# Epsilon of four layer norms as a third triple of the aggregated statistics

## The edit

The statistics buffer of each block grows from six numbers (two triples, which `bn_stats` writes) to nine. The third triple is set once at the start, with two memsets on VectorE: zeros in its first two numbers and 128 times epsilon in its last. `bn_aggr` reads all nine. The addition of epsilon (16 instructions on VectorE), its buffer and its semaphores are gone, and GpSimd's root reads the variance as the aggregation left it. VectorE waits once for the memsets ahead of the first aggregation.

```diff
-        stats = sb("stats", [P, 4, BLK, 6])
+        stats = sb("stats", [P, 4, BLK, 9])
-        var_eps = sb("var_eps", [P, 4, BLK])
...
             def root(stage, i):
-                nc.gpsimd.tensor_tensor(rstd[:, stage, i:i + 1], var_eps[:, stage, i:i + 1], minus_half[:, :],
-                                        ALU.pow)._wait_ge(s_eps[stage], i + 1).then_inc(s_root[stage], 1)
+                nc.gpsimd.tensor_tensor(rstd[:, stage, i:i + 1], mv[:, stage, i, 1:2], minus_half[:, :],
+                                        ALU.pow)._wait_ge(s_aggr[stage], i + 1).then_inc(s_root[stage], 1)
...
             v.memset(us[:, :, 0:1], 1.0 / P ** 0.5).then_inc(s_vset, 1)
+            v.memset(stats[:, :, :, 6:8], 0.0).then_inc(s_vset, 1)
+            v.memset(stats[:, :, :, 8:9], P * EPS_LN).then_inc(s_vset, 1)
             v.memset(max_wide[:, :, :, :].rearrange("p q i c -> p (q i c)").bitcast(F32), 0.0).then_inc(s_vset, 1)
...
             def moments(stage, i):
-                v.bn_stats(stats[:, stage, i, :], BRANCH[stage][i][:, 0:P])._wait_ge(s_y[stage], i + 1).then_inc(s_stats[stage], 1)
+                v.bn_stats(stats[:, stage, i, 0:6], BRANCH[stage][i][:, 0:P])._wait_ge(s_y[stage], i + 1).then_inc(s_stats[stage], 1)
             def aggr(stage, i):
+                if (stage, i) == (0, 0):
+                    dve.wait_ge(s_vset, 5)
                 v.bn_aggr(mv[:, stage, i, :], stats[:, stage, i, :])._wait_ge(s_stats[stage], i + 1).then_inc(s_aggr[stage], 1)
-            def eps(stage, i):
-                v.tensor_scalar(var_eps[:, stage, i:i + 1], mv[:, stage, i, 1:2], EPS_LN, None, ALU.add)._wait_ge(s_aggr[stage], i + 1).then_inc(s_eps[stage], 1)
```

More of the change, by code:

```diff
@@ L291, in build_program @@
         s_aggr = [sem(f"norm_{k}_moments_ready") for k in range(4)]
-        s_eps = [sem(f"norm_{k}_variances_ready") for k in range(4)]
         s_root = [sem(f"norm_{k}_inverse_deviations_ready") for k in range(4)]
@@ L792, in _ @@
             last_ctx_recip(1); last_ctx_norm(1); copy_power(1); moments(0, 0); moments(0, 1); aggr(0, 0); aggr(0, 1)
-            eps(0, 0); eps(0, 1); copy_power(2); moments(0, 2); norm(0, 0); moments(0, 3); norm(0, 1); copy_t(0, 0)
-            aggr(0, 2); aggr(0, 3); eps(0, 2); copy_t(0, 1); copy_power(3); eps(0, 3); norm(0, 2); copy_b(0)
+            copy_power(2); moments(0, 2); norm(0, 0); moments(0, 3); norm(0, 1); copy_t(0, 0)
+            aggr(0, 2); aggr(0, 3); copy_t(0, 1); copy_power(3); norm(0, 2); copy_b(0)
@@ L795, in _ @@
             copy_b(1); norm(0, 3); copy_t(0, 2); copy_b(2); copy_t(0, 3); copy_b(3); moments(1, 0); aggr(1, 0)
-            eps(1, 0); norm(1, 0); moments(1, 1); aggr(1, 1); eps(1, 1); moments(1, 2); norm(1, 1); aggr(1, 2)
-            eps(1, 2); moments(1, 3); norm(1, 2); aggr(1, 3); eps(1, 3); add(0, 0); norm(1, 3); add(1, 0); add(0, 1)
+            norm(1, 0); moments(1, 1); aggr(1, 1); moments(1, 2); norm(1, 1); aggr(1, 2)
+            moments(1, 3); norm(1, 2); aggr(1, 3); add(0, 0); norm(1, 3); add(1, 0); add(0, 1)
@@ L798, in _ @@
             add(2, 0); add(1, 1); add(0, 2); add(3, 0); add(2, 1); add(0, 3); add(1, 2); add(4, 0); add(3, 1)
             add(1, 3); add(2, 2); add(5, 0); add(4, 1); add(2, 3); add(3, 2); add(6, 0); add(5, 1); add(3, 3)
-            add(4, 2); moments(2, 0); add(6, 1); aggr(2, 0); add(4, 3); add(5, 2); eps(2, 0); add(7, 1); add(5, 3)
-            add(6, 2); norm(2, 0); moments(2, 1); add(6, 3); add(7, 2); aggr(2, 1); eps(2, 1); add(7, 3); add(8, 2)
-            norm(2, 1); add(8, 3); moments(2, 2); aggr(2, 2); eps(2, 2); product(0); norm(2, 2); moments(2, 3)
@@ L803, in _ @@
-            aggr(2, 3); eps(2, 3); product(1); norm(2, 3); moments(3, 0); aggr(3, 0); eps(3, 0); norm(3, 0)
-            moments(3, 1); aggr(3, 1); eps(3, 1); product(2); norm(3, 1); product(3); moments(3, 2); aggr(3, 2)
-            eps(3, 2); moments(3, 3); aggr(3, 3); eps(3, 3); norm(3, 2); norm(3, 3)
+            add(4, 2); moments(2, 0); add(6, 1); aggr(2, 0); add(4, 3); add(5, 2); add(7, 1); add(5, 3)
+            add(6, 2); norm(2, 0); moments(2, 1); add(6, 3); add(7, 2); aggr(2, 1); add(7, 3); add(8, 2)
@@ L807, in _ @@
+            norm(2, 1); add(8, 3); moments(2, 2); aggr(2, 2); product(0); norm(2, 2); moments(2, 3)
+            aggr(2, 3); product(1); norm(2, 3); moments(3, 0); aggr(3, 0); norm(3, 0)
+            moments(3, 1); aggr(3, 1); product(2); norm(3, 1); product(3); moments(3, 2); aggr(3, 2)
+            moments(3, 3); aggr(3, 3); norm(3, 2); norm(3, 3)
         @block.tensor
```

## The program it belongs to

```python
def _layernorm(x, axis=-1, eps=1e-05):
    m = jnp.mean(x, axis=axis, keepdims=True)
    v = jnp.var(x, axis=axis, keepdims=True)
    return (x - m) / jnp.sqrt(v + eps)

# x: (8, 512, 128) float32
x = _layernorm(x + attention(x))          # 16 heads of 8, causal, latent keys and values of rank 32
x = _layernorm(x + low_rank_mlp(x))       # 128 -> 32 -> 512, gelu, -> 32 -> 128
x = _layernorm(x + recurrence(x))         # h_t = A h_(t-1) + B x_t, y_t = C h_t; A, B, C spectrally normalised
x = _layernorm(x + quantised_mlp(x))      # silu(x Wg) * (x Wu), Wd; integer weights of 384
```

## Where the time went without the edit

| | before |
|---|---|
| median of 3 runs | 100.14 us (99.96 to 100.28) |
| the profiled execution's own time | 100.14 us |
| its span on the slowest core | 98.6 us (97.4 to 98.6 over the 8 cores) |
| TensorE matmuls busy | 91.4 us (93%) |
| VectorE busy | 69.0 us (70%), 215 instructions |
| ScalarE busy | 52.7 us (53%) |
| GpSimd busy | 45.0 us (46%) |

### Profiler output for the unedited kernel

One profiled execution on the slowest core, in us unless ns is written; L12 is line 12 of the kernel. 1 busy time (PEld: TensorE's weight loads), 2 busy tenths in 40 slices (PEclk: granted clock), 3 DMA queues, 4 the chain that ended last, 5 costly groups with the idle time before them and its releaser, 6 DMA issues.

```text
span 98.6 us, 2428 instructions; the slowest of 8 cores (97.4 to 98.6 us)
## 1 busy us (share of the span) xinstructions
PE 91.4 (93%) x807; PEld 60.8 (62%) x807; DVE 69.0 (70%) x215; ACT 52.7 (53%) x124; POOL 45.0 (46%) x106
## 2 busy tenths in 40 slices
PE   4899899999999999999999799999999999999940
PEld 1332445476768245435345258788789999999940
DVE  3878789988739749989422234994547799886861
ACT  3147663583548727968979487137866800413200
POOL 6505991013897719998897700440242002233240
PEclk9999999999999579999999999999999999999997
DMA  0452765043000000000120000000000000000001
GB/s 0 153 137 82 123 90 75 9 121 125 5 0 8 0 2 4 7 2 0 51 38 0 0 0 0 7 0 0 0 0 0 10 0 0 0 0 7 27 27 53
DMA packets 2787, 2.86 MB, mean 29 GB/s; under 512 B 856, under 2 KB 2232, under 8 KB 2776
## 3 DMA queue, kind: packets, MB, share of 16 engines
q1 hardware_dynamic: 2344, 2.06, 9.1%
q0 software_dynamic: 288, 0.40, 2.0%
q10 hardware_dynamic: 144, 0.26, 0.7%
HBM read 1.64 MB, written 0.26 MB: 19 GB/s over the span
## 4 chain that ended last, share of the span: by engine, by line
PE 63%; POOL 18%; DVE 6%; issue 5%; DMA 3%; ACT 2%; POOLq 1%
POOL scales L470 7%; PE bank_s L1196 5%; POOL probs L487 5%; PE bank_s L1157 4%; POOL nrm L459 3%; PE bank_ctx L1022 3%; PE bank_misc L900 3%; DMA w<-w_in 3%; PE bank_s L822 3%; PE bank_s L1206 3%; PE bank_s L958 2%; PE bank_misc L1196 2%; PE bank_s L1113 2%; PE bank_misc L1142 2%; PE bank_s L1096 2%
## 5 line engine op out<-in xcount | busy, mean ns | idle before, releaser
L577 ACT ACTIVATE probs<-bank_s 128x512 f32<-128x512 f32 x40 | 21.7, 597 | 6.7 <-PE bank_s L1000 3.1
L496 POOL TENSOR_TENSOR rstd<-var_eps,minus_half 128x1 f32<-128x1 f32 x16 | 8.8, 551 | 31.0 <-DVE var_eps L755 30.8
L690 DVE TENSOR_REDUCE row_max<-bank_s 128x4 f32<-128x512 f32 x16 | 10.6, 686 | 2.4 <-PE bank_s L980 2.4
L1022 PE MATMUL bank_ctx<-probs,v_aug 128*9 128x512 f32 (+3 forms) x128 | 11.9, 462 | 0.0
L688 DVE TENSOR_REDUCE row_max<-bank_s 128x1 f32<-128x512 f32 x16 | 10.3, 683 | 1.3 <-PE bank_s L980 1.3
L758 DVE TENSOR_SCALAR xn<-bank_s,mv,rstd 128x128 f32<-128x128 f32 x16 | 6.5, 407 | 2.3 <-POOL rstd L496 2.2
L979 PE MATMUL bank_s<-causal_x,ident_x 64*128 64x256 bf16 (+1 forms) x40 | 8.0, 260 | 0.0
L487 POOL TENSOR_SCALAR_AFFINE_SELECT probs<-probs 128x512 f32<-128x512 f32 x12 | 7.5, 632 | 1.0 <-ACT probs L577 1.0
L470 POOL TENSOR_SCALAR scales<-scales,eps_scaled,nrm 3x1 f32<-3x1 f32 x20 | 6.7, 334 | 1.6
L749 DVE BATCH_NORM_STATS2 stats<-bank_s 128x6 f32<-128x128 f32 x16 | 4.7, 296 | 3.5 <-PE bank_s L1106 2.9
L608 ACT ACTIVATE hid<-bank_s,b 128x128 f32<-128x128 f32 x16 | 4.5, 376 | 4.8 <-PE bank_s L1157 4.8
(11 more groups left out here) (211 smaller groups left out, 231.7 us busy)
## 6 DMA issues: line engine op xcount, KB each, us to landing
wi<-wi_in SPq DMA_DIRECT2D x1, 576.0 KB, 5.4
wabc<-wabc_in SPq DMA_DIRECT2D x1, 384.0 KB, 3.3
qk<-parts SPq DMA_DIRECT2D x6, 64.0 KB
qk<-parts POOLq DMA_DIRECT2D x6, 64.0 KB, 4.2
xT<-xT_in ACTq DMA_DIRECT2D x1, 256.0 KB, 3.6
out<-xn SPq DMA_DIRECT2D x4, 64.0 KB, 1.5
qk<-max_rows SPq DMA_DIRECT2D x12, 2.0 KB
w<-w_in SPq DMA_DIRECT2D x1, 80.0 KB, 3.1
```

The costliest lines, as they stand in the source:

```text
L496: nc.gpsimd.tensor_tensor(rstd[:, stage, i:i + 1], var_eps[:, stage, i:i + 1], minus_half[:, :], ALU.pow)._wait_ge(s_eps[stage], i + 1).th ...
L577: nc.scalar.activation(prob_tile(n, kind, pp, u), bank_s2[:, k % 3, :], ACT.Exp, scale=SCALE)._wait_ge(s_s2, k + 1).then_inc(s_exp, 1)
L690: best = v.tensor_reduce(row_max[:, n, 0:THIRDS + 1, pp, u], scores.rearrange("p (t c) -> p t c", c=P), AX_X, ALU.max)
L1022: last = mm(bank_ctx[32 * h:32 * h + HD + 1, j * P:SEQ], v_aug[:, j, HPQ * n + h, :], prob_block(n, j, h), start=(j == 0), stop=(j == KEY_ ...
```

## Forecast, written ahead of the run

The prediction took TensorE as the bound between 64.3 and 94.2 us. Its terms, -0.18 -0.21 +0.05 +0.13 = -0.21 us, gave 99.93; with less waiting around transposes it put the likeliest at 99.88 us, range 99.5 to 100.3.

## Timing with the edit

The kernel needs nearly the same time, 0.41% less.

The kernel took 99.67 us (median of 9 runs, 99.43 to 99.93) against 100.11 us before (median of 9, 99.96 to 100.28). The ratio is 0.9959, with a 95% interval of 0.9944 to 0.9974: 0.41 us less, between 0.26 and 0.56. The profiled execution took 99.67 us; its slowest core spans 98.1 us (97.3 to 98.1 over the cores). Executions more than 1.5% above the fastest of their kernel, most of them with a core at a lower clock, are left out of all times and ratios here, and such cores out of the stretches.

A forecast was written before the change was run, and what follows sets the result against it.

The forecast's parts named there:

- Removed additions in layers 2 and 3 buy nothing: Between 64.3 and 94.2 us TensorE is the bound and VectorE has room to spare, so removing these additions saves nothing.
- First norm, 0.18 us saved from an unbroken run of VectorE work, while GpSimd's roots just keep pace: Behind the attention, 61.40 to 64.32, two additions take 0.19 us of VectorE's run; 0.18 us counted as saved.
- The prediction's case of a slower kernel: Front memsets cost 0.2 us each, first normalisation waits for GpSimd's root and saves nothing: 100.4 us; slower by over 0.3%: 0.13.
- Tail, 0.21 us less the longer aggregation: At the end, addition and hand-over take 0.20 to 0.23 us between aggregation and roots; all of it saved, 0.21 us.
- Longer aggregation, 0.05 us over three on the chain: Aggregation reads nine numbers instead of six, 0.01 to 0.03 us more each, three on the chain: 0.05 us added.
- Two memsets at the front cost 0.13 us and shift everything: New memsets ahead of zeroing max_wide, in VectorE's run to the key copy, cost 0.13 us.
- The half of the step on propagation: At the front, everything after the first scores is shifted by the two memsets' 0.13 us.
- A few tenths of a wait less around the transposes: Around the transposes of norms 1 and 2, less waiting may add to the gain; likeliest time put at 99.88, not 99.93.
- faster by over 0.3%: Outcome class for the whole kernel: time falls by more than 0.3%, chance 0.40.
- within 0.3%: Outcome class for the whole kernel: time stays within 0.3% of before, chance 0.47.

## Afterwards

### Why the prediction had the sign and the places, but sized the front wrong and took one path for another

The main cause of the 0.41 us is that the addition of epsilon left the chain at two places. From TensorE's first transpose back of the attention's last contexts to the transpose of the second block of the first norm the way got 0.17 us shorter (4.12 to 3.95), and from the last layer's third statistics to the last norm 0.18 us (2.04 to 1.86). With the additions put back in layers 1 and 4 alone, both went back to 4.12 and 2.04 us and the time to 1.001 of before (0.9985 to 1.0035). With them put back in layers 2 and 3 alone the ratio stayed at 0.9969 (0.9952 to 0.9987) and none of these ways moved by over 0.01 us.

- **Removed additions in layers 2 and 3 buy nothing** because TensorE has no wait between 64.3 and 94.2 us: right, and shown by putting them back.
- **First norm, 0.18 us saved from an unbroken run of VectorE work, while GpSimd's roots just keep pace:** measured 0.17, but the path was another, and that the size fits is partly luck. The roots did not keep pace. In the kernel before, the first norm waited for the first root. These are the rows of GpSimd and VectorE before (start, us, engine, line; the two roots share a row, and the first takes 0.57 us of it and ends at 63.29):

```profile
62.72 1.10 POOL L496 TENSOR_TENSOR rstd<-var_eps,minus_half 128x1 f32<-128x1 f32 x2 [6.25 <-DVE var_eps L755]
63.02 0.29 DVE L749 BATCH_NORM_STATS2 stats<-bank_s 128x6 f32<-128x128 f32 x1
63.32 0.41 DVE L758 TENSOR_SCALAR xn<-bank_s,mv,rstd 128x128 f32<-128x128 f32 x1
63.65 0.29 DVE L749 BATCH_NORM_STATS2 stats<-bank_s 128x6 f32<-128x128 f32 x1
63.86 0.41 DVE L758 TENSOR_SCALAR xn<-bank_s,mv,rstd 128x128 f32<-128x128 f32 x1
```

  and after, where the first root ends at 63.00:

```profile
62.43 1.10 POOL L494 TENSOR_TENSOR rstd<-mv,minus_half 128x1 f32<-128x1 f32 x2 [6.08 <-DVE mv L755]
62.85 0.29 DVE L749 BATCH_NORM_STATS2 stats<-bank_s 128x6 f32<-128x128 f32 x1
63.06 0.40 DVE L758 TENSOR_SCALAR xn<-bank_s,mv,rstd 128x128 f32<-128x128 f32 x1
```

  A norm that waits for nothing starts 0.21 us behind the statistics ahead of it (63.65 to 63.86, and 62.85 to 63.06). The first norm before started 0.30 us behind them, 0.03 us behind the end of its root. So about 0.10 of the 0.17 us is that wait, which vanished because the root no longer stands behind an addition and starts 0.17 us earlier in the stretch. Another 0.06 us is VectorE's own run, in which the copy of a matrix power starts that much earlier; the rest is 0.01 us here and there. VectorE gained no more than 0.06 us because the copy now waits for TensorE's product of that power, which ends at 62.49, 0.03 us ahead of it. All this is alike on the eight cores and returned with the additions of layers 1 and 4; neither half was taken away alone. Leaving the third triple out as well gave nothing more there. The prediction's case of a slower kernel had the norm wait for GpSimd's root "so that nothing is saved there": it did wait, and just that wait was saved.
- **Tail, 0.21 us less the longer aggregation:** measured 0.18. All of a VectorE instruction counted, with its hand-over, because a serial chain of statistics, aggregation, addition, root and norm stands there with nothing beside it. The chain before has the aggregation there as

```profile
94.55 0.19 DVE mv L752
```

  so from its end at 94.74 to the root at 95.00 it was 0.26 us, and not the 0.20 to 0.23 of the prediction, of which 0.07 us stayed (94.43 to 94.50 after). Thus 0.19 us went, less 0.01 for the longer aggregation.
- **Longer aggregation, 0.05 us over three on the chain:** mis-sized. It takes 189 ns with nine numbers and 175 with six, and shows once, at the end, with 0.01 to 0.02 us. At the first norm the wait for TensorE hides it.
- **Two memsets at the front cost 0.13 us and shift everything:** this is the step that failed. They cost 0.06 us on VectorE's way to the zeroing of the next buffer, and 0.00 us at the first score matmul, which starts 1.45 us behind the memset of v_aug (the preset ahead of them) with the two memsets and without. The durations of rows overlap, and the trace before shows it one row ahead of those that I read:

```profile
9.96 0.11 DVE L664 MEMSET v_aug<- 128x64 f32 x1
```

  That memset took 0.11 us by its row, and the next one began 0.06 us behind its start. The rows of the two new ones are 0.09 and 0.07 us; sixteen more such memsets took 0.51 us together, 0.03 each. The Trainium skill, "Perfetto Trace Analysis", section "Optimizing Scalar/DVE Operations", says that the profiled latency of such an instruction is about twice the time it holds the engine, as the acknowledgement of its write overlaps with the next. Halving the two rows by that rule gives an estimate of 0.08 us together; the trace shows the overlap, with 0.06. The half of the step on propagation is right only beyond a threshold: with sixteen more memsets 0.44 of 0.51 us reached TensorE. The row that I read, TensorE waiting 0.29 us for the key copy, names who ended the wait, and not whether that copy's own end hung on the memsets ahead of it. It did not quite: the copy took 0.75 us when it started early, 0.68 with the two memsets and 0.63 with sixteen more, and ended at the same 1.30 us behind v_aug in the first two cases.
- **"A few tenths of a wait less around the transposes", put at 0.05 and placed at the norms of layers 2 and 3:** 0.03 measured, but behind the first norm's last transpose; it stayed with the additions of layers 2 and 3 put back.

Corrected, the sum is -0.17 - 0.03 - 0.18 = -0.38 us, inside the measured 0.26 to 0.56. The forecast of 99.88 us stood 0.21 us above the measured 99.67: 0.13 of it is what was charged for the front, and 0.03 that the kernel before measured 100.11 and not 100.14. The measured gain of 0.41% lies in the class "faster by over 0.3%", to which the prediction gave 0.40, less than the 0.47 for "within 0.3%".

What stays open: what sets the end of the key copy while it starts early. Its start moved by 0.06 us and its end did not, in both kernels with few memsets; which neighbour holds it was not isolated. It also wasn't tried to place the two memsets elsewhere; with them left out, first scores and time are the same within the noise.

### What to carry to other kernels

A small instruction is worth its length plus its hand-over where it stands in a serial chain behind the bound engine's work (here 0.18 us at the tail), and nothing where another engine has its queue full. So count places and not instructions: of 16 removed, the eight of two layers carry the gain. Where two engines work towards the same instruction, follow both paths: an instruction that waits for one of them starts later behind its neighbour than its like elsewhere (0.30 us against 0.21 here). Before a delay is charged to an engine that waits, look at whether the awaited instruction starts right behind the delayed one and has its shortest length. After a removal, look for the next thing that ends the wait: it caps what any further removal brings.

### What the runs showed beside it

Some cores of an execution run one stretch of the attention at the lower clock. Granted clock of TensorE in three stretches of core 4 before (window, length, busy (instructions), clock, DMA share, GB/s):

```profile
28.00:32.00 4.00, 4.00 (x43) 1.00 0.03 5
32.00:36.00 4.00, 4.00 (x31) 0.57 0.01 1
36.00:40.00 4.00, 3.91 (x52) 1.00 0.01 3
```

and of core 0 of the same execution:

```profile
32.00:36.00 4.00, 4.00 (x51) 1.00 0.00 1
```

A mean of 0.57 is most of the stretch at 1.2 GHz; TensorE was busy for all of it and of the stretch ahead. It costs about 1.4 us by the end of the attention (v_aug to the transpose back 50.1 to 50.2 us in such cores of the changed kernel, 48.6 to 48.7 in the others). In the profiles of the kernel before and of the changed one the cores that had it (five of eight in each) reached v_aug's memset by 10.0 us of their own trace, and those without it at 10.4 us or later. The start alone does not decide it: with epsilon left out altogether, a core that was there at 9.9 us did not have it and one at 10.1 us had. Where the cores that start early have it, they give back their lead.

With sixteen more memsets at the front it is more common: 51 of 72 cores had a mean clock of 0.983 or less, against 35 of 72 after the change. In the profile of that kernel cores that reached v_aug at 10.4 to 10.5 us had it too, with spans of 98.8 to 99.0 us, and so had one at 12.1 us, whose span of 100.6 us set the time of that execution, 102.19 us. The slowest core of an execution spans 99.0 us there on average and 98.1 us after the change, 0.9 us as in the times, of which the memsets themselves explain 0.44. That the rest comes from late cores at the lower clock fits these figures and is not shown; why the later cores fell into it was not isolated.
